# A feature-cross kernel: squares taken from the gathered rows, a second low part on VectorE, and products that read both factors from SBUF

### Which function is being tuned?

```python
def _cin_layer(h, x0, W, b):
    z = jnp.einsum('bhd,bmd->bhmd', h, x0).reshape(bsz, H * M, d)
    out = jnp.einsum('bcd,oc->bod', z, W) + b[None, :, None]
    return jax.nn.relu(out)
out0 = _cin_layer(e, e, W0, b0)            # 32 x 32 pairs -> 128
next_hidden, direct0 = out0[:, :64, :], out0[:, 64:, :]
direct1 = _cin_layer(next_hidden, e, W1, b1)   # 64 x 32 pairs -> 128
z = jnp.sum(jnp.concatenate([direct0, direct1], axis=1), axis=-1)
h = jnp.concatenate([z, dense_ctx], axis=1)
h = jnp.maximum(h @ W_top1 + b_top1, 0.0)
h = jnp.maximum(h @ W_top2 + b_top2, 0.0)
y = h @ W_top3
```

### What was edited?

- For the products of chunks from 2 on, the second factor is read where the DMA put it: `x_u` in place of `u_ps`, and `hid_x` (now doubled) in place of `hid_ps`. ScalarE's copies of these chunks are gone.
- The squares of layer 0 for these chunks are formed by ScalarE from the gathered rows of two chunks at once, compactly (128x256), in a plain and a high version; GpSimd subtracts the low version, three transfers bring the high (twice) and low versions into the layout of the contraction. A further pack of weights is loaded for them.
- In the steady chunks 4 to 13, slot 9 goes from "N" to "V". Chunk 14 keeps the old letters.
- `h1` takes the place of a buffer no longer needed then, and the weights of the top network are loaded at chunk T - 3.

```diff
-WHO_FIRST = {-1: "NN", 0: "NNNNVNNNNV", 1: "NNNVNGGNGN", 2: "NGNGVGNNGN", 3: "NGNGVGNNGN", T - 1: "--GVGGVGGV"}
-WHO = "GNGGVGNGGN"
+WHO_FIRST = {-1: "NN", 0: "NNNNVNNNNV", 1: "NNNVNGGNGN", 2: "NGNGVGNNGN", 3: "NGNGVGNNGN", T - 2: "GNGGVGNGGN",
+             T - 1: "--GVGGVGGV"}
+WHO = "GNGGVGNGGV"
...
-                return x_v[:, t % 2, 2 * s:2 * (s + n), :], u_ps[:, :]
+                return x_v[:, t % 2, 2 * s:2 * (s + n), :], u_ps[:, :] if t < BY_DMA else x_u[:, t % 2, :]
             a, k = (s - NL0) // 4, (s - NL0) % 4
-            return x_f[:, t % 2, 2 * k:2 * (k + n), :], hid_ps[:, a, :]
+            return x_f[:, t % 2, 2 * k:2 * (k + n), :], hid_ps[:, a, :] if t < BY_DMA else hid_x[:, t % 2, a, :]
...
+            def load_squares(n):
+
+                sp.wait_ge(sqc_low, n)
+                if n >= 2:
+
+                    sp.wait_ge(out0_ready, 2 * n)
+                for r, part in enumerate((sqc_hi, sqc_hi, sqc_lo)):
+                    rows = sq2[r * F:(r + 1) * F, :, :, :].rearrange("f q e c -> f (q e c)")
+                    sp.dma_start(rows.bitcast(F32), part[:, :, :].rearrange("p e c -> p (e c)").bitcast(F32),
+                                 ).then_inc(sq_loaded, 16)
...
+                t, s = SEQ[g]
+                if s == 7 and t % 2 == 0 and t + 2 < T:
+                    n = t // 2 + 1
+                    pool.wait_ge(sqc_ready, n)
+                    if n >= 2:
+
+                        pool.wait_ge(sq_loaded, 48 * (n - 1))
+                    pool.tensor_tensor(sqc_lo[:, :, :], sqc[:, :, :], sqc_hi[:, :, :],
+                                       ALU.subtract).then_inc(sqc_low, 1)
...
+            def compact_squares(n):
+
+                for t in (2 * n, 2 * n + 1):
+                    act.wait_ge(gathered[t], 16 * RJ)
+                if n >= 2:
+                    act.wait_ge(sq_loaded, 48 * (n - 1))
+                    act.wait_ge(sqc_low, n - 1)
+                rows = emb[:, 2 * n:2 * n + 2, :]
+                nc.scalar.activation(sqc[:, :, :], rows, ACT.Square)
+                nc.scalar.activation(sqc_hi[:, :, :], rows, ACT.Square).then_inc(sqc_ready, 1)
...
-            def copy_hidden(t, a):
-                n = t - BY_DMA
-                act.wait_ge(hid_loaded[a], 16 * (n + 1))
-
-                act.wait_ge(z_ready, products(AT[t - 1, S_A + 3 if a == 0 else S_B + 3]))
-                nc.scalar.copy(hid_ps[:, a, :], hid_x[:, a, :]).then_inc(hid_copied, 1)
...
-                        if s == 0:
+                        if s == 0 and t + 1 < BY_DMA:
                             square_high(t + 1)
-                        if s == 1:
+                        if s == 1 and t + 1 < BY_DMA:
                             square_masked(t + 1)
...
-                            if t + 1 >= BY_DMA:
-                                copy_hidden(t + 1, 0)
-                    if s == 3 and t >= BY_DMA:
-                        copy_hidden(t, 1)
...
-                    if s == (8 if t == 0 else 7) and t + 2 < T:
-                        copy_u(t + 2)
...
-                        if s == (4 if t == 0 else 3):
+                        if s == 4 and t == 0:
                             squares(t + 1)
...
+                if t >= BY_DMA:
+                    if t == BY_DMA:
+                        pe.wait_ge(w_sq2_ready, 1)
+                    pe.wait_ge(sq_loaded, 48 * (t // 2))
+                    nc.tensor.matmul(p_out0[:, :].rearrange("p (q c) -> p q c", q=RQ), w_sq2[:, :],
+                                     sq2[:, :, t % 2, :], start=False, stop=True).then_inc(out0_ready, 1)
+                    return
```

More of the change, by code:

```diff
@@ L113 @@
 PACK0 = {"sel": 2 * HH, "w0_sq": O, "w0_sq_low": O, "b1": 1, "sq_scale": 1, "sq_bias": 1, "sq_sign": 1, "w_sign": 1}
+PACK_SQ = {"sq": O, "sq_low": O, "sign": 1}
 PACK_W0 = {"w0_a": W0_TILES * O, "w0_b": W0_TILES * O}
@@ L136, in build @@
     pack_w0 = dram("pack_w0", (P, sum(PACK_W0.values())))
+    pack_sq = dram("pack_sq", (P, sum(PACK_SQ.values())))
     w1 = dram("w1", (P, W1_TILES * O))
@@ L161, in build @@
         sq_r = sb("sq_r", [P, C], F32R)
+        sqc = sb("sqc", [P, 2, RJ * D])
+        sqc_hi = sb("sqc_hi", [P, 2, RJ * D], F32R)
+        sqc_lo = sb("sqc_lo", [P, 2, RJ * D], F32R)
+        sq2 = sb("sq2", [P, RQ, 2, RJ * D], F32R)
+        c_sq = sb("c_sq", [P, sum(PACK_SQ.values())])
+        at_sq = columns(PACK_SQ)
+        w_sq2_hi = sb("w_sq2_hi", [P, O], F32R)
+        w_sq2 = sb("w_sq2", [P, O], F32R)
         z = sb("z", [P, NZ, 2, C])
@@ L167, in build @@
         hid_sb = sb("hid_sb", [H, C])
-        hid_x = sb("hid_x", [P, 2, C])
+        hid_x = sb("hid_x", [P, 2, 2, C])
         direct = sb("direct", [P, C])
@@ L194, in build @@
         feat1 = sb("feat1", [P, T, RB])
-        h1 = sb("h1", [P, H1 // P, BC])
+        h1 = x_u[:, 0, :].rearrange("p (k b) -> p k b", b=BC)
         h2 = sb("h2", [P, H2 // P, BC])
@@ L226, in build @@
         sq_ready = sem("sq_ready")
+        sqc_ready = sem("sqc_ready")
+        sqc_low = sem("sqc_low")
+        sq_loaded = sem("sq_loaded")
+        pack_sq_loaded = sem("pack_sq_loaded")
+        w_sq2_high = sem("w_sq2_high")
+        w_sq2_ready = sem("w_sq2_ready")
         z_ready = sem("z_ready")
@@ L237, in build @@
         hid_loaded = [sem(f"hid_loaded{a}") for a in range(2)]
-        hid_copied = sem("hid_copied")
         direct_ready = sem("direct_ready")
@@ L299, in load_layer0 @@
                 if t >= 2:
-                    sp.wait_ge(sq_masked, t - 1)
+                    if t - 2 < BY_DMA:
+                        sp.wait_ge(sq_masked, t - 1)
+                        sp.wait_ge(u_copied, t - 1)
                     sp.wait_ge(z_ready, products(AT[t - 3, 1]))
@@ L319, in repeat_hidden @@
                 sp.wait_ge(hid_ready, n + 1)
-                if n >= 1:
-                    sp.wait_ge(hid_copied, 2 * n)
+                if n >= 2:
+                    sp.wait_ge(z_ready, products(AT[t - 2, S_B + 3]))
                 for a in range(2):
                     rows = hid_sb[a * HH:(a + 1) * HH, :].unsqueeze(1).to_broadcast([HH, FJ, C])
-                    sp.dma_start(hid_x[:, a, :], rows).then_inc(hid_loaded[a], 16)
+                    sp.dma_start(hid_x[:, t % 2, a, :], rows).then_inc(hid_loaded[a], 16)
             def load_fields(t, halves=(0, 1)):
@@ L350, in _ @@
             store_rows(2)
+            sp.dma_start(c_sq[:, :], pack_sq).then_inc(pack_sq_loaded, 16)
             for t in range(T):
@@ L359, in _ @@
                     repeat_hidden(t + 1)
-                if t == 3:
+                if t % 2 == 0 and t + 2 < T:
+                    load_squares(t // 2 + 1)
+                if t == T - 3:
                     sp.dma_start(top[:, :], pack_top).then_inc(top_loaded, 16)
@@ L494, in _ @@
                         move_direct()
+                    if s == 5 and t % 2 == 0 and t + 2 < T:
+                        compact_squares(t // 2 + 1)
+                    if t == 0 and s == 8:
+                        act.wait_ge(pack_sq_loaded, 16)
+                        nc.scalar.copy(w_sq2_hi[:, :], c_sq[:, at_sq["sq"]]).then_inc(w_sq2_high, 1)
                     if t + 1 < T:
-                        if s == 0:
+                        if s == 0 and t + 1 < BY_DMA:
                             square_high(t + 1)
-                        if s == 1:
+                        if s == 1 and t + 1 < BY_DMA:
                             square_masked(t + 1)
@@ L562, in multiply @@
                         dve.wait_ge(v_loaded[(t + 1) % 2], 16 * ((t + 1) // 2 + 1))
-                    dve.wait_ge(u_copied, t + 2)
+                    if t + 1 < BY_DMA:
+                        dve.wait_ge(u_copied, t + 2)
+                    else:
+                        dve.wait_ge(u_loaded[(t + 1) % 2], 16 * ((t + 1) // 2 + 1))
                 else:
@@ L569, in multiply @@
                     else:
-                        dve.wait_ge(hid_copied, 2 * (t - BY_DMA) + 1 + a)
+                        dve.wait_ge(hid_loaded[a], 16 * (t - BY_DMA + 1))
                 if g + n > NZ:
@@ L620, in _ @@
                         w1_low_part(1)
+                    if t == 0 and s == 9:
+                        nc.vector.tensor_scalar(sq2[3 * F:P, :, :, :].rearrange("f q e c -> f (q e c)"),
+                                                c0[3 * F:P, 0:1].to_broadcast([F, 2 * C]), 0.0, 1.0, ALU.mult, ALU.add)
+                        dve.wait_ge(w_sq2_high, 1)
+                        nc.vector.scalar_tensor_tensor(w_sq2[:, :], w_sq2_hi[:, :].bitcast(F32), c_sq[:, at_sq["sign"]],
+                                                       c_sq[:, at_sq["sq_low"]], ALU.mult,
+                                                       ALU.add).then_inc(w_sq2_ready, 1)
                     if s == (3 if t == T - 1 else 1) and t >= 2:
@@ L771 @@
     by_r = np.tile(np.array([[1, 1, -1, 0], [0, 0, 1, 0], [0, 0, 0, 1]], np.float32)[:, None, :], (1, F, 1))
+    own = w0[np.arange(F), np.arange(F)]
```

(8 more changed lines are left out.)

### What did one profiled run look like?

How to read it: one execution, slowest core, us unless ns; L and a number is a source line. 1 busy time by engine, 2 the same in 40 slices (tenths; PEclk the granted TensorE clock), 3 DMA queues, 4 the chain that set the end, 5 groups by cost and what they waited for, 6 DMA issues and landing times.

```text
span 294.3 us, 4042 instructions; the slowest of 8 cores (288.0 to 294.3 us)
## 1 busy us (share of the span) xinstructions
PE 258.9 (88%) x898; PEld 167.3 (57%) x898; DVE 240.6 (82%) x232; ACT 179.3 (61%) x237; POOL 225.3 (77%) x119
## 2 busy tenths in 40 slices
PE   0065973598999999899999999999999999999996
PEld 0022431355565667575767676666767676767774
DVE  1145980998899985999999999999999999898952
ACT  2022423255564846769787868686868695777832
POOL 3121540259999999699998989898989898999960
PEclk9999998599999999999999999999999999999999
DMA  5598999839789799958797979897968697923000
GB/s 103 164 189 295 345 282 283 293 75 251 255 234 320 192 308 356 344 149 333 214 316 215 285 258 247 288 278 260 305 239 269 274 254 281 236 122 71 0 2 0
DMA packets 19192, 67.58 MB, mean 230 GB/s; under 512 B 3025, under 2 KB 6242, under 8 KB 13026
## 3 DMA queue, kind: packets, MB, share of 16 engines
q1 hardware_dynamic: 17625, 65.86, 72.2%
q0 software_dynamic: 1024, 1.05, 2.3%
q10 hardware_dynamic: 521, 0.43, 0.5%
HBM read 58.41 MB, written 1.57 MB: 204 GB/s over the span
## 4 chain that ended last, share of the span: by engine, by line
PE 60%; DMA 16%; issue 10%; DVE 6%; SPq 4%; POOL 3%; ACT 1%; DVEq 0%; ACTq 0%; POOLq 0%
PE p_out L692 58%; DMA x_v<-x_rows 13%; DVE z L577 3%; POOL z_lo L391 2%; DMA emb<-table,row_sb 2%; SPq L337 1%; PE p_out L647 1%; DVE z_lo L583 1%; DVE pair L577 1%; DMA x_rows<-emb 1%; SPq L295 1%; DVE sq_r L552 0%; DVE feat L592 0%; SPq L362 0%; SPq L325 0%
## 5 line engine op out<-in xcount | busy, mean ns | idle before, releaser
L391 POOL TENSOR_TENSOR z_lo<-z,z_hi 128x1024 fp32r<-128x1024 f32 x82 | 194.2, 2405 | 14.7 <-ACT z_hi L470 14.4
L577 DVE TENSOR_TENSOR z<-x_f,hid_ps 128x1024 f32<-128x1024 f32 x109 | 129.9, 1215 | 8.2 <-PE p_out L692 3.6
L692 PE MATMUL p_out<-z,w_t 128*128 128x512 f32 x236 | 112.8, 610 | 19.0 <-DVE z L577 19.0
L470 ACT CAST z_hi<-z 128x1024 fp32r<-128x1024 f32 x82 | 85.6, 1046 | 20.5 <-DVE z L577 18.4
L692 PE MATMUL p_out<-z_hi,w_hi 128*128 128x512 f32 x202 | 92.8, 460 | 2.4 <-ACT z_hi L470 2.4
L692 PEld LDWEIGHTS p_out<-z,w_t 128*128 128x128 f32 x236 | 45.9, 195 | 60.2 <-issue 56.0
L692 PE MATMUL p_out<-z_hi,w_lo 128*128 128x512 f32 x202 | 79.7, 395 | 0.0
L692 PE MATMUL p_out<-z_lo,w_hi 128*128 128x512 f32 x202 | 64.6, 401 | 9.5 <-DVE z_lo L583 7.3
L377 POOL DMA_INDIRECT emb<-table,row_sb x32 | 30.6, 956 | 41.5 <-DVE z L577 33.9
L577 DVE TENSOR_TENSOR z<-x_v,u_ps 128x1024 f32<-128x1024 f32 x32 | 38.7, 1219 | 24.8 <-DMA x_v<-x_rows 14.1
L692 PEld LDWEIGHTS p_out<-z_hi,w_hi 128*128 128x128 f32 x202 | 38.0, 188 | 20.6 <-issue 13.6
(11 more groups left out here) (49 smaller groups left out, 78.4 us busy)
## 6 DMA issues: line engine op xcount, KB each, us to landing
x_f<-x_rows SPq DMA_DIRECT2D x32, 1024.0 KB
x_v<-x_rows SPq DMA_DIRECT2D x15, 1024.0 KB, 11.5
hid_x<-hid_sb SPq DMA_DIRECT2D x28, 256.0 KB, 3.7
x_u<-x_rows SPq DMA_DIRECT2D x15, 256.0 KB
top<-pack_top SPq DMA_DIRECT2D x1, 1028.0 KB
x_v<-x_rows SPq DMA_DIRECT2D x2, 512.0 KB, 6.0
w_t<-w SPq DMA_DIRECT2D x2, 512.0 KB, 12.5
x_rows<-emb SPq DMA_DIRECT2D x14, 64.0 KB
```

Source lines behind the costliest of these rows:

```text
L391: pool.tensor_tensor(z_lo[:, buf, :, :], z[:, buf, :, :], z_hi[:, buf, :, :], ALU.subtract).then_inc(zl_pool, 1)
L470: nc.scalar.copy(z_hi[:, g % NZ, :, :], product_of(g)).then_inc(zh_ready, 1)
L577: nc.vector.tensor_tensor(dst, rows, other.unsqueeze(1).to_broadcast([P, 2 * n, C]), ALU.mult).then_inc(z_ready, 1)
L692: last = nc.tensor.matmul(dst, w, x, start=(first and i == 0), stop=(ends and i == len(work) - 1))
```

### How fast was the old version?

| | before |
|---|---|
| median of 3 runs | 297.75 us (297.18 to 316.38) |
| the profiled execution | 296.3 us, span 294.3 us on the slowest core |
| TensorE (PE) busy | 258.9 us, 88% |
| VectorE (DVE) busy | 240.6 us, 82% |
| GpSimd (POOL) busy | 225.3 us, 77% |
| ScalarE (ACT) busy | 179.3 us, 61% |
| chain that ended last | PE 60%, DMA 16%, issue 10%, DVE 6%, POOL 3%, ACT 1% |
| low parts on GpSimd (L391) | x82, mean 2405 ns |
| products on VectorE, `z<-x_f,hid_ps` (L577) | x109, mean 1215 ns |

### Did it help?

The changed kernel took 425.38 us (median of 4 runs, 424.26 to 426.51); the kernel before, run beside it, spans 297.18 to 316.38 us. The ratio is 1.43, 95% interval 1.423 to 1.4371, so about 128 us were lost. Two of the four runs of before, 314.64 and 316.38 us, were disturbed and are left out of the ratio.

The account below looks back on a forecast made before the run. TensorE bounds the steady chunks before; afterwards VectorE and GpSimd taking turns decide. Eleven chunks add 126 us, chunks 2 and 3 add 13, the last 10: 149 us, 447 us, taken as 430 for overlap, range 350 to 455.

Parts of the forecast that it names:

- The main step: Steady chunks: VectorE products and GpSimd subtractions, both reading two SBUF tensors, take turns; 26.6 us a chunk instead of 15.16, 11.4 more.
- The serial sum: Steady chunk: ten VectorE products at 1.215 us plus six GpSimd subtractions at 2.404 us, one after another, 26.6 us.
- The forecast of 430 us: Whole kernel: turns add 149 us, giving 447 us, lowered to 430 because instructions should partly overlap; slower 0.74.
- overlap of products and subtractions: VectorE beside GpSimd: some of each instruction's time should overlap the other's, so 430 us was taken instead of 447.
- The rival of turns taken within an instruction: VectorE beside GpSimd: turns within an instruction may halve the loss to 75 us, 373 us in all; no separate chance given.
- The step that failed: TensorE, ten chunks: one product goes from plain to split form, 1.88 to 1.40 us; 0.3 expected each, 3 us together.
- off the path: ScalarE copies and VectorE squares: claimed not to lie on the path that sets the end; no size given.

### Why was the prediction right?

- **The main step: large products and GpSimd's subtractions take turns once both read two SBUF tensors, which costs about 11 us a chunk.** It held, at 10.1 us a chunk over ten chunks (25.4 us instead of 15.3), and it is the cause of the outcome. With the kernel before changed only in where the products read their second factor, the time was 422.85 us, against 425.38 for the whole change. With the whole change but this factor back in PSUM it was 302.36 us. With the factors in SBUF and nearly all of GpSimd's subtractions taken out it was 317.61 us, and a product took 1.26 us on average instead of 2.13. With each of GpSimd's large subtractions replaced by two fills of zeros, which write SBUF and read nothing, it was 316.43 us, and a product took 1.218 us.
- **The size.** The serial sum, 10 x 1.215 + 6 x 2.404 = 26.6 us a chunk, compares with 25.4 us on average over ten chunks. The forecast of 430 us had allowed for overlap of products and subtractions, and little of it was there: in a row, products start 1.13 us apart (248.44 and 249.57 us) though each is recorded with 1.21, and with 1.13 the same sum is 25.7 us. So the 430 came close to the 425.38 in part for another reason than the one given. What ran side by side with GpSimd was left out of the sum rightly: VectorE's low parts, which read one input from PSUM, and its reductions, 1.21 and 0.67 us each.
- **The rival of turns taken within an instruction, at 373 us.** The trace speaks for whole instructions. A product waited up to 3802 - 1208 = 2594 ns, a GpSimd part at most 3373 - 2368 = 1005 ns, roughly the length of the other one, and products that met nobody took 1.21 us. Had the two shared evenly within an instruction, a product would by an estimate from these numbers last 2 x 1.21 = 2.42 us at most, and products lasted up to 3.80.
- **The step that failed: 3 us gained from one slot of the lighter form, with everything else in the change at no cost.** With the second factor back in PSUM and the rest of the change kept, the kernel was 1.0119 of before (1.0065 to 1.0173), about 3.5 us slower instead of 3 faster. The size of the gain on TensorE was right at best: of the steady chunks, those without GpSimd's added small subtraction took 14.85 to 15.19 us instead of 15.16. What the step put at nothing was the work added on the other engines. The five chunks with that subtraction took 15.29 to 16.12 us, and one chunk took 20.68 us on the slowest core instead of 15.40, with VectorE waiting 8.38 us in it for rows. The queue that issues the transfers stood 21.0 us at the squares' low part, and VectorE waited 16.7 us for rows instead of 3.9. That the queue's wait is the reason is read from the trace; no run took it away. Whether the ScalarE copies that the change drops lay off the path, as the prediction said, no run shows by itself.

The Trainium skill, page "SBUF — State Buffer", section "Who interferes with whom", says that a VectorE instruction with two SBUF inputs contends with a GpSimd instruction that reads SBUF and not with one that only writes it. This case's runs agree on both halves: a product took 2.13 us on average beside subtractions and 1.218 us beside fills. The Trainium skill, page "SBUF — State Buffer", section "Summary: rules for kernel authors", says that of such a pair the one issued second blocks until the first is done. The product of 3.40 us issued 0.37 us after a GpSimd part agrees with it; a small GpSimd subtraction that waited while three products issued after it ran (188.30 us, below) does not, and there the measurement decides.

### What carries over to other kernels?

Where GpSimd reads SBUF beside VectorE, give each large VectorE instruction at most one SBUF input; this is shown here for fp32 products of 128x1024 beside fp32 subtractions. ScalarE's copies to PSUM (about 0.58 us each, on an engine with room) look like waste and bought 10 us a chunk (15.16 us with them, 25.4 without). Before such a copy is removed, look in the trace for what runs on GpSimd at that time: busy shares alone don't show the collision, since a waiting VectorE is recorded as busy. A good sign is one group whose instructions of equal size spread from 1208 to 3802 ns.

Where a new small step feeds a queue that issues in order, look at what stands behind it in the queue.

### What did the runs show of the hardware?

- VectorE's wait lies within the instruction's recorded length, and not in the idle time ahead of it: the products show "0.0" idle while they doubled in length.
- The turns are not always even. Beside back-to-back products, a GpSimd subtraction of 128x256 was issued at 188.30 us and lasted 4.76 us; one product ended, three more ran in that time, and it ended just after VectorE went on to a low part from PSUM, at 192.38 us. These are the lines of GpSimd and of VectorE from the timelines of the kernel whose large GpSimd subtractions are replaced by fills:

```profile
188.30 4.76 POOL L427 TENSOR_TENSOR sqc_lo<-sqc,sqc_hi 128x256 fp32r<-128x256 f32 x1
```

```profile
186.71 2.35 DVE L630 TENSOR_TENSOR z<-x_f,hid_x 128x1024 f32<-128x1024 f32 x2
188.98 1.23 DVE L630 TENSOR_TENSOR pair<-x_f,hid_x 128x1024 f32<-128x1024 f32 x1
190.11 2.35 DVE L630 TENSOR_TENSOR z<-x_v,x_u 128x1024 f32<-128x1024 f32 x2
192.38 1.22 DVE L636 TENSOR_TENSOR z_lo<-pair,z_hi 128x1024 fp32r<-128x1024 f32 x1
```

- The indirect gathers that GpSimd issues got longer too: 1275 ns on average in the changed kernel, 956 before, and 976 with the second factor back in PSUM. In the kernel without GpSimd's large subtractions one took 0.94 us beside products with a factor in PSUM (at 60.63 us) and others 1.76 and 1.95 us beside products from SBUF (at 74.47 and 76.54 us).
